# Far rows of two of four query tiles: indirect DMAs from DRAM and PE transposes in place of one-hot matmuls

## What was changed

`PICKED` is 2: tiles 0 and 1 (units 0 to 7) keep one-hots. For tiles 2 and 3 (units 8 to 15) the index lists stay on chip as integers in `slots`, transposed by DVE; the 96-wide rows are stored once per pass to DRAM (`table`), and POOL fetches 128 rows at a time with an indirect DMA, 8 per unit, 64 per pass: 20 are issued in bridge and 44 in attend. PE transposes a unit's eight [128, 96] blocks where it gathered before. Far scores of these units read the queries in place (8 columns instead of 40), and weighing reads the values straight from the fetched rows. POOL's `place_queries` (units 0 to 7 alone) moves to ACT, `norm_probs` and a memset move to DVE, ACT's `keep_values` remains for units 0 to 7, POOL's loops over single semaphores become range clears, and a reset of the fetches' semaphores is added at the start of a pass.

```diff
 # Signals
+        self.rows_stored = sem("rows_stored")
+        self.rows_landed = [sem(f"rows_landed{n}") for n in range(ROW_UNITS)]
...
 # project, SP
-            for i in range(TILES):
...
+            for i in range(PICKED):
+                sp.wait_ge(a.far_idx_kept, i + 1)
                 sp.dma_start(k.picks[tile(i), :], k.idx_h[:, i, :]).then_inc(a.far_idx_stored, 16)
-            sp.wait_ge(a.far_idx_stored, 16 * TILES)
+            sp.wait_ge(a.gk_soft, 1)
+            sp.dma_start(k.table[0:L, :].rearrange("(i p) c -> p i c", p=P), k.G).then_inc(a.rows_stored, 16)
+            sp.wait_ge(a.far_idx_stored, 16 * PICKED)
 # project, POOL
-            for s in a.of_attend + a.of_stores:
-                nc.gpsimd.sem_clear(s)
+            landed = a.rows_landed
+            nc.gpsimd.dma_reset(range(landed[0].num, landed[-1].num + 1))
+            nc.gpsimd.sem_clear(range(a.of_attend[0].num, a.of_stores[-1].num + 1))
 # project, DVE
                 else:
-                    ins = ve.tensor_copy(k.idx_h[:, i, :], idx_u[:, :])
+                    link(ve.tensor_copy(idx_f[:, :], idx_u[:, :]))
+                    link(ve.transpose(idx_s[:, :], idx_f[:, :]))
+                    ins = ve.tensor_copy(k.slots[:, i - PICKED, :], idx_s[:, :])
+PICKED = 2
+ROW_UNITS = 4 * (TILES - PICKED)
+BRIDGE_FETCHES = 20
 # bridge, POOL (the split into three bf16 parts is for tiles 0 and 1 alone)
+            pool.wait_ge(a.rows_stored, 16)
+            for f in range(BRIDGE_FETCHES):
+                k.fetch_rows(f)
 # attend, PE
+            def rows_T(n):
+                reg, r = gathered(n)
+                r.start(pe, f"g{n}", *copied(n))
+                pe.wait_ge(a.rows_landed[n - NEAR], 128)
+                for u in range(8):
+                    last = nc.tensor.transpose(reg[0:96, u // 4, (u % 4) * P:(u % 4 + 1) * P], k.rows[:, n - NEAR, u, :], C("ident"))
                 last.then_inc(r.full, 1)
...
+                        if n < NEAR:
+                            last = mm(reg[32 * g:32 * g + 32, u, :], keys[:, t, :], QX[:, n % 2, t, :], start=True, stop=True)
+                        else:
+                            last = mm(reg[32 * g:32 * g + 32, u, 0:HEADS], keys[:, GR * u + g, :], k.QS[:, :, at], start=True, stop=True)
...
-                        last = mm(octet_out(qd)[:, 32 * t8:32 * t8 + 32], V[:, i % 2, t, :],
+                        value = V[:, i, t, :] if i < PICKED else k.rows[:, OCT * i - NEAR + qd, t8, 64:96]
+                        last = mm(octet_out(qd)[:, 32 * t8:32 * t8 + 32], value,
...
-            gather(8)
+            rows_T(8)
             far_scores(6)
             probs_T(0)
...
 # attend, SP: load_idx(8) to load_idx(15) are gone
 # attend, POOL: place_queries and norm_probs are gone
-            for s in a.of_project + a.of_latents:
-                nc.gpsimd.sem_clear(s)
+            nc.gpsimd.sem_clear(range(a.of_project[0].num, a.of_latents[-1].num + 1))
+            for f in range(BRIDGE_FETCHES, 8 * ROW_UNITS):
+                k.fetch_rows(f)
 # attend, ACT
+            place_identity()
+            place_queries(0)
...
-            keep_values(8)
...
 # attend, DVE: one_hots(8) to one_hots(15) are gone
             recips(0)
+            norm_probs(0)
...
 # build
+        k.table = q_scratch.rearrange("a c h l -> (a c h l)").bitcast(F).rearrange("(t c) -> t c", c=96)
+        def fetch_rows(f):
+            n, u = f // 8, f % 8
+            at = 8 * (n % 4) + u
+            nc.gpsimd.indirect_dma_start(k.rows[:, n, u, :], None, k.table[0:L, :], bass.IndirectOffsetOnAxis(
+                ap=k.slots[:, n // 4, at:at + 1], axis=0)).then_inc(signals.rows_landed[n], 16)
```

More of the change, by code:

```diff
@@ L287, in __init__ @@
         self.out_stored1 = sem("out_stored1")
+        nums = [s.num for s in self.of_project + self.of_latents + self.of_attend + self.of_stores]
+        assert nums == list(range(nums[0], nums[-1] + 1))
 class Core:
@@ L313, in project @@
     score, best = sb("score", [P, 2, L]), sb("best", [P, FAR])
-    idx_u, idx_f = sb("idx_u", [P, FAR], U32), sb("idx_f", [P, FAR])
+    idx_u, idx_f, idx_s = sb("idx_u", [P, FAR], U32), sb("idx_f", [P, FAR]), sb("idx_s", [P, FAR])
     hT = sb("hT", [P, WIN + L])
@@ L971, in keep_indices @@
                     ins = ve.tensor_tensor(k.idx_h[:, i, :], idx_f[:, :], C("fill0"), ALU.add)
-                else:
-                    ins = ve.tensor_copy(k.idx_h[:, i, :], idx_u[:, :])
+                elif i < PICKED:
+                    ins = ve.tensor_copy(k.idx_h[:, i, :], idx_u[:, :])
+                else:
+                    link(ve.tensor_copy(idx_f[:, :], idx_u[:, :]))
+                    link(ve.transpose(idx_s[:, :], idx_f[:, :]))
+                    ins = ve.tensor_copy(k.slots[:, i - PICKED, :], idx_s[:, :])
                 if i < TILES - 1:
@@ L1415, in _ @@
         def _(pool):
-            rest = sb("rest", [P, TILES, 96])
-            nc.gpsimd.tensor_copy(k.G3[:, 0, :, :], k.G).then_inc(a.part_kept, 1)
+            rest, near = sb("rest", [P, PICKED, 96]), k.G[:, 0:PICKED, :]
+            nc.gpsimd.tensor_copy(k.G3[:, 0, :, :], near).then_inc(a.part_kept, 1)
             pool.wait_ge(a.part_kept, 1)
-            nc.gpsimd.tensor_tensor(rest[:, :, :], k.G, k.G3[:, 0, :, :], ALU.subtract).then_inc(a.part_kept, 1)
+            nc.gpsimd.tensor_tensor(rest[:, :, :], near, k.G3[:, 0, :, :], ALU.subtract).then_inc(a.part_kept, 1)
             pool.wait_ge(a.part_kept, 2)
@@ L1460, in attend @@
     UNITS = TILES * OCT
+    NEAR = PICKED * OCT
     UT = P // OCT
@@ L1463, in attend @@
     idxb = k.idxb
-    onehot = sb("onehot", [P, 2, TILES, UT * FAR], BF)
+    onehot = sb("onehot", [P, 2, PICKED, UT * FAR], BF)
     KF = sb("KF", [96, OCT, UT, FAR])
-    QX = sb("QX", [96, OCT, UT, NQ])
-    V = sb("V", [P, 2, 32, CKV])
+    QX = sb("QX", [96, 2, UT, NQ])
+    V = sb("V", [P, PICKED, 32, CKV])
     J = SLOTS + FAR
@@ L1513, in gather @@
             def gather(n):
-                i = n // OCT
                 reg, r = gathered(n)
@@ L1518, in gather @@
                 r.start(pe, f"g{n}", *copied(n))
+                i = n // OCT
                 for e in range(2):
@@ L1524, in gather @@
                                       start=(j == 0 and c == 0), stop=(j == tiles[-1] and c == 2))
+                last.then_inc(r.full, 1)
+            def rows_T(n):
[4 more added lines that the diff above has]
+                    last = nc.tensor.transpose(reg[0:96, u // 4, (u % 4) * P:(u % 4 + 1) * P], k.rows[:, n - NEAR, u, :], C("ident"))
                 last.then_inc(r.full, 1)
@@ L1542, in far_scores @@
                 pe.wait_ge(*ready)
-                pe.wait_ge(a.q_ready, n + 1)
+                if n < NEAR:
+                    pe.wait_ge(a.q_ready, n + 1)
                 for u in range(8):
                     for g in range(GR):
-                        t = 8 * g + u
-                        last = mm(reg[32 * g:32 * g + 32, u, :], keys[:, t, :], QX[:, n % OCT, t, :], start=True, stop=True)
+                        t, at = 8 * g + u, (n // OCT) * P + 32 * g + 8 * (n % OCT) + u
+                        if n < NEAR:
+                            last = mm(reg[32 * g:32 * g + 32, u, :], keys[:, t, :], QX[:, n % 2, t, :], start=True, stop=True)
+                        else:
+                            last = mm(reg[32 * g:32 * g + 32, u, 0:HEADS], keys[:, GR * u + g, :], k.QS[:, :, at], start=True, stop=True)
                 last.then_inc(r.full, 1)
@@ L1612, in _ @@
             far_scores(5)
-            gather(8)
+            rows_T(8)
             far_scores(6)
             probs_T(0)
-            gather(9)
+            rows_T(9)
             far_scores(7)
@@ L1619, in _ @@
             local_scores(2)
-            gather(10)
+            rows_T(10)
             far_scores(8)
             project_out(0)
-            gather(11)
+            rows_T(11)
             far_scores(9)
             turn_back(0)
-            gather(12)
+            rows_T(12)
             far_scores(10)
             probs_T(1)
-            gather(13)
+            rows_T(13)
             far_scores(11)
@@ L1632, in _ @@
             local_scores(3)
-            gather(14)
+            rows_T(14)
             far_scores(12)
             project_out(1)
-            gather(15)
+            rows_T(15)
             far_scores(13)
@@ L1671, in _ @@
             load_idx(7)
[L1672 to L1679, removed]
             store(0)
@@ L1728, in _, with place_identity, place_queries @@
             nc.scalar.preload_act_table_set("natural_log_exp_and_others")
+            def place_identity():
+                op(QX[:, :, :, HEADS:].rearrange("p o t c -> p (o t) c"),
+                   C("istack", 96).unsqueeze(1).broadcast_to([96, 2 * UT, CKV]), ACT.Copy)
+            def place_queries(n):
+                far_read(act, n - 2)
+                i, o = n // OCT, n % OCT
```

(48 more changed lines are left out.)

## The program it belongs to

```python
c_kv = x @ W_dkv
_, idx = jax.lax.top_k(I, 96)                      # local window first (inf), then far keys
key_c = (c_kv @ W_uk)[bi, idx]                     # gather by idx, per query
value = (c_kv @ W_uv)[bi, idx]
kr_sel = (x @ W_kr)[bi, idx]
key_r = _pope(kr_sel, angles_k)                    # rotated by rank in the list
scores = (einsum('bhld,bhlkd->bhlk', q_c, k_c) + einsum('bhld,blkd->bhlk', q_r, key_r)) * scale
attn = softmax(scores)
out = einsum('bhlk,bhlkd->bhld', attn, v)
```

## The kernel as it stood

| | |
|---|---|
| time, median of 3 runs | 1180.8 us (1176.49 to 1183.43) |
| profiled execution | 1172.82 us, span 1171.0 us |
| mean granted TensorE clock | 0.932 |
| PE busy | 941.4 us (80%) |
| DVE busy | 693.3 us (59%) |
| ACT busy | 522.4 us (45%) |
| POOL busy | 337.1 us (29%) |
| gather matmuls, L1523, x816 | 198.3 us |

### Profiler output for the unedited kernel

The page is one execution under the profiler, slowest core; times in us unless marked ns, Lnnn a source line. Parts: engine busy times, 40 slices in busy tenths (PEclk is TensorE's granted clock), DMA queues, the critical chain, the costliest instruction groups (busy, mean ns, idle before and its releaser), DMA issues. The chain is left out here.

```text
span 1171.0 us, 26922 instructions
## 1 busy us (share of the span) xinstructions
PE 941.4 (80%) x10820; PEld 519.2 (44%) x10820; DVE 693.3 (59%) x1347; ACT 522.4 (45%) x1500; POOL 337.1 (29%) x282
## 2 busy tenths in 40 slices
PE   4788978887598987798678898788858889778885
PEld 2253443555335353465434536255543443535553
DVE  2645865954362795685436398577444448758543
ACT  1365664233436475233425546513343655641334
POOL 0331740411032381321023166132103307504200
PEclk9999997998799998899789999889978999989997
DMA  7010003210000011321001000221000100032100
GB/s 291 1 33 10 20 25 81 75 40 5 8 22 13 9 25 37 91 56 32 4 8 33 1 19 16 71 84 44 17 6 5 33 10 19 25 75 70 38 16 6
DMA packets 51081, 43.05 MB, mean 37 GB/s; under 512 B 6080, under 2 KB 43456, under 8 KB 50624
## 3 DMA queue, kind: packets, MB, share of 16 engines
q1 hardware_dynamic: 50944, 41.16, 12.9%
HBM read 26.33 MB, written 1.18 MB: 23 GB/s over the span
## 5 line engine op out<-in xcount | busy, mean ns | idle before, releaser
L1523 PE MATMUL PS<-onehot,G 128*96 128x512 bf16 x816 | 198.3, 397 | 27.5 <-DVE onehot L1811 27.5
L1523 PEld LDWEIGHTS PS<-onehot,G 128*96 128x96 bf16 x816 | 100.3, 128 | 105.9 <-DVE onehot L1811 31.4
L1820 DVE TENSOR_TENSOR KF<-PS,rots 96x1024 f32<-96x1024 f32 x64 | 77.9, 1217 | 97.5 <-PE PS L1523 97.4
L1736 ACT ACTIVATE V<-PS 128x256 f32<-128x256 f32 x64 | 24.5, 383 | 210.9 <-PE PS L1547 210.8
L788 ACT ACTIVATE S<-PS,nmax 128x128 f32<-128x128 f32 x256 | 90.1, 397 | 7.7 <-DVE nmax L1026 7.5
L699 POOL TENSOR_TENSOR kN<-pa,pb 128x512 f32<-128x512 f32 x32 | 40.8, 1274 | 148.5 <-DVE pa L1009 148.5
L703 POOL TENSOR_TENSOR S<-S,rrec 128x1024 f32<-128x1024 f32 x32 | 60.7, 1898 | 63.2 <-DVE rrec L1031 63.2
L1702 POOL TENSOR_TENSOR SC<-SC,jrec 128x1280 f32<-128x1280 f32 x12 | 30.0, 2498 | 161.2 <-DVE jrec L1866 161.2
L433 PE MATMUL PS<-hT,wts 128*128 128x512 f32 x128 | 71.3, 640 | 5.1 <-ACT hT L766 4.0
L776 ACT ACTIVATE sq<-PS 128x512 f32<-128x512 f32 x64 | 38.1, 595 | 82.3 <-PE PS L434 61.7
L1698 POOL COPY QX<-QS 96x256 f32<-96x256 f32 x64 | 42.8, 691 | 90.9 <-PE PS L1547 90.9
(11 more groups left out here) (232 smaller groups left out, 1899.3 us busy)
## 6 DMA issues: line engine op xcount, KB each, us to landing
idxb<-idx_scratch SPq DMA_DIRECT2D x32, 256.0 KB, 3.3
xn<-idx_scratch SPq DMA_DIRECT2D x32, 256.0 KB, 3.4
v<-v SPq DMA_DIRECT2D x56, 128.0 KB, 2.3
QS<-qa SPq DMA_DIRECT2D x64, 64.0 KB, 2.0
consts<-consts_dram SPq DMA_DIRECT2D x1, 2691.5 KB, 9.1
wts<-weights_dram SPq DMA_DIRECT2D x1, 2560.0 KB, 19.2
QS<-q_loc SPq DMA_DIRECT2D x8, 256.0 KB, 3.5
x_next<-x_dram SPq DMA_DIRECT2D x5, 256.0 KB, 4.4
```

Source lines behind the costliest of these rows:

```text
L1523: last = mm(reg[0:96, e, :], k.G3[:, c, j, :], onehot[:, n % 2, j, e * 512:(e + 1) * 512], start=(j == 0 and c == 0), stop=(j == tiles[-1] ...
L1820: ve.tensor_tensor(keys, reg[0:96, :, :].rearrange("p a (t r) -> p (a t) r", r=FAR), k.rank_tab.unsqueeze(1).broadcast_to([96, UT, FAR]), ...
```

## Measured

New time over old: 0.9194, so faster.

The changed kernel takes 1084.48 us (median of 4 runs, 1083.68 to 1085.53) against 1179.16 us of the kernel before on the same chip: a ratio of 0.9194, 95% interval 0.9163 to 0.9226. The change saves 94.7 us, 23.7 us a pass.

A forecast was written before the change was run, and what follows sets the result against it. PE was taken to bound the kernel from 227 us of the first pass to tile 2's weighing at 296 us. Of 24 us leaving PE, 22 us a pass, 88 us in four passes, gave 1094 us, range 1062 to 1165 us.

The forecast's parts named there:

- PE bounds the far part: 24 us of matmuls leave it, the one-hot builds go as well, and 22 us a pass are left of that: First pass, 227 to 296 us: transposes replace 32.7 us of gathers, 8.5 us stay, 24 us leave PE; gain 22 us a pass.
- DVE's and ACT's chain then limits: Tiles 2 and 3 after the change: DVE's keys, 1.22 us a unit, and ACT's exponentials, 8 x 0.41 us and more a tile.
- A fetch costs a little over 1 us: POOL's fetches in bridge and attend: expected price of each, with no row pricing one, so that most of the gain arrives.
- The limit of 1.2 us for those of attend: Attend: the other 44 fetches must end by about 252 us, when the shortened schedule wants the last unit, 1.2 us each.
- 20 fetches have 28 us in bridge: Bridge: POOL is free from 171 us and attend begins at 199 us, which allows 1.4 us a fetch.
- Break-even near 1.5 us a fetch: Fetches in bridge and attend: the price at which the change gains nothing; 2 us each would give about 1260 us.
- a little: Start of blocks: what the range clears may add to the gain, with no size given.
- the total of 22 us a pass: Far part of attend: net gain expected from the 24 us leaving PE, 88 us in four passes.

## Afterwards

### Why the prediction was right, and where its terms were off

The main cause of the 94.7 us is that the far part of attend lost three works at once, of which the matmuls were the largest: gather matmuls on PE, one-hot builds on DVE, and ACT's copies of the values. Cut alone in the kernel before, the matmuls of units 8 to 15 gave 65.1 us (1176.8 to 1111.6 us), their one-hot builds alone 27.7 us, both together 92.4 us, and the copies of the values out of the far-score banks another 22.7 us on top (1084.4 to 1061.7 us). The three together are worth about 115 us. The changed kernel stands 22.8 us above that last run, which has no fetches: its project is 1.5 us a pass longer, its bridge 3.2 us and its attend 1.8 us, 26 us in four passes of the profiled executions. The fetches cost more than these 23 us, though: with half as many of them the changed kernel took 1049.7 us, 34.7 us less, and 12 us below the run without any. So the change also gains about 12 us or more that the three cuts do not show (they leave one one-hot build a unit in place, for instance), and the fetches take back about 35 us or more.

- "PE bounds the far part: 24 us of matmuls leave it, the one-hot builds go as well, and 22 us a pass are left of that": the size came out, the reason only in part. Both works cut together gave 23.1 us a pass, but the matmuls alone, cut to about the length of the transposes, 16.3 us and the builds alone 6.9 us, so PE and DVE bound the stretch together. With the matmuls cut alone PE's busy time in the first attend block fell by 16.5 us only, at a granted clock of 0.78 instead of 0.91, and PE still waited 7.4 us for one-hots.
- "DVE's and ACT's chain then limits": true in part. The copies of values belonged to this chain and were not in the sum: 5.7 us a pass. But the queue of fetches limits the changed kernel too: with half as many, attend is 6.1 us a pass shorter.
- "A fetch costs a little over 1 us": 1.25 us with its gap. No row had priced it, so this was a guess that came near. The limit of 1.2 us for those of attend was just missed: PE waited 2.76 us for the last unit in the first pass; with that unit moved later in PE's and DVE's order the kernel took 1074.7 us.
- "20 fetches have 28 us in bridge": the first is issued at 172.6 us, not 171, and the last ends at 200.0 us, and attend opens 3 us later. Bridge is 3.0 us longer a pass; with 16 fetches there it was 30.7 instead of 33.0 us, so 2.3 us of this are the queue's. With half as many fetches in all the kernel took 1049.7 us.
- Project grows by 1.7 us a pass, which was not foreseen. With the DVE steps that make offsets moved to bridge it fell to 131.6 us and the kernel to 1077.6 us.
- "Break-even near 1.5 us a fetch": with 80 instead of 64 fetches, which is 1.56 us per useful fetch, the kernel took 1162.3 us against 1178.8 us. On the line through this point and the changed kernel, break-even is at 1.63 us, an estimate.
- The range clears were put down as "a little". With single clears the changed kernel took 1100.9 us: 16.4 us hang on them, since 73 clears delay the queue of fetches by 5.1 us.

That the total of 22 us a pass came so near the measured 23.7 us is in part luck: the gains left out (the copies of values and the 12 us that the cuts do not show) and the costs left out (bridge, project, last unit) nearly cancel. What stays open is how much of what attend lost was saved by the normalisation on DVE (1.49 us an operation, 2.50 us on POOL before), by the 8 columns of far scores in place of 40, and by the builds that the cuts leave in; no run separates these.

### What to carry to other kernels

When a transfer replaces computation, price the issuing engine's queue, not the bytes: 64 fetches at 1.25 us each are 80 us of POOL in a pass of 262 us, and once that queue sets an end, everything ahead of it on that engine counts in full, semaphore clears and barriers too. A producer, its consumer and a side copy from the same bank can each hold one stretch, so cut each alone and all together before one of them is called the bound. Where a fixed program order makes an engine wait for the last transfer, moving that one use later wins time without a cheaper transfer: here it gave 9.8 us, and with 18 fetches in bridge and the offsets made there 24.7 us (1059.8 us), of the 34.7 us that half as many fetches gave.

### What the runs showed that was not expected

**DVE holds up POOL's fetches, and POOL's computations hold up DVE.** 218 of the 256 fetches of the profiled execution took at most 1.05 us, nearly all of those 0.94 to 0.95 us; 38 took up to 2.15 us. 29 of these 38 overlap a DVE tensor_tensor on two tensors in SBUF. From POOL's and DVE's timelines of the changed kernel:

```profile
186.89 0.95 POOL L2153 DMA_INDIRECT rows<-q_scratch,slots  x1 [0.31 <-issue]
188.15 1.97 POOL L2153 DMA_INDIRECT rows<-q_scratch,slots  x1 [0.30 <-issue]
190.42 0.95 POOL L2153 DMA_INDIRECT rows<-q_scratch,slots  x1 [0.30 <-issue]
```
```profile
188.08 1.22 DVE L1377 TENSOR_TENSOR prod<-soft,consts 128x1024 f32<-128x1024 f32 x1
```

The fetch issued 0.07 us into a DVE operation of 1.22 us took 1.02 us longer than its neighbours. All of these 29 were issued while such an operation was running, and were longer by what was left of it less about 0.13 us: 1.02 us with 1.15 us left, 0.68 us with 0.81 us left (at 194.17 us), 0.21 us with 0.34 us left (at 179.05 us). A fetch that was already running when such an operation began kept its 0.95 us, even one issued only 0.06 us before it (at 245.85 us), and the operation its usual length (1.49 us there). All 256 together took 19 us more than at 0.945 us each; what stretched the other nine is open. The Trainium skill, GPSIMD Engine Reference, section Key points, says that this engine shares its SBUF interfaces with VectorE, with contention when a DVE instruction has two SBUF inputs; the trace agrees, with these 29 fetches. No run took these DVE operations away, so the cause rests on these times.

The other way round it shows not at the fetches but at POOL's computations. In the second pass the small casts of the index lists on DVE ended when POOL's operation on two SBUF tensors did, first DVE, then POOL:

```profile
391.86 0.17 DVE L973 CAST idx_f<-idx_u 128x32 f32<-128x32 uint32 x1
...
413.27 1.16 DVE L979 CAST idx_f<-idx_u 128x32 f32<-128x32 uint32 x1
...
414.71 0.93 DVE L981 CAST slots<-idx_s 128x32 uint32<-128x32 f32 x1
```
```profile
412.31 2.08 POOL L680 TENSOR_TENSOR relu<-relu 128x896 f32<-128x896 f32 x1
414.47 1.13 POOL L683 TENSOR_TENSOR score<-relu 128x448 f32<-128x448 f32 x1
```

A cast of the same form took 0.17 us at 391.86 us, when POOL had been idle, and 1.16 us beside a POOL operation. This is the likely reason why so small a conversion lengthens project; in the kernel before, the single cast of this list took 1.17 us at this place too, and the change adds a transpose and a second cast.

**Landing is not the limit.** Of the run with half the fetches the trace gives 2.3, 2.5 and 4.5 us (least, median, most) from issue to landing. The Trainium skill, DMA: Bandwidth & Descriptors, section Anatomy of one DMA — SWDGE (gpsimd) path, gives 2.0 us plus the bytes over its rate for a DMA of this kind, by which 49,152 bytes would take 2.1 us (an estimate from that page); the trace is near it, 2.5 us in the median. But what counted was the 1.25 us from one issue to the next.

**The kernel before was slower in its later passes.** Windows of the attend block of its first and third pass, then of the changed kernel's (us, PE, PEld, DVE, ACT, POOL busy, granted clock, DMA share, GB/s):

```profile
199.00:317.80 118.80, 89.38 (x1748) 57.94 (x1748) 69.12 (x135) 40.40 (x152) 23.34 (x23) 0.91 0.13 38
...
762.70:887.20 124.50, 94.63 (x1748) 60.43 (x1748) 69.23 (x135) 40.39 (x152) 23.57 (x23) 0.87 0.13 36
```
```profile
203.00:298.70 95.70, 69.92 (x1668) 51.35 (x1669) 60.33 (x111) 43.08 (x153) 45.99 (x48) 0.84 0.19 47
...
728.30:823.30 95.00, 68.64 (x1668) 50.27 (x1668) 60.17 (x111) 43.46 (x153) 45.93 (x48) 0.84 0.19 48
```

With the same number of matmuls PE was busy 5.3 us longer in the third pass, at a granted clock of 0.87, than in the first, at 0.91, and the block took 5.7 us longer. The changed kernel has a lower clock in this block, 0.84, but its blocks differ by 1 us at most. So its gain from the start of attend to the next pass is 23.1 us in the first pass and 29.5 us in the third. What half the clock costs shows at the probability transposes of tiles 0 and 1 in its first pass, eight matmuls each: 1.06 us at a granted clock of 1.00 (2.4 GHz), 1.89 us at 0.53, near the level of 1.2 GHz:

```profile
233.50:234.70 1.20, 1.12 (x10) 1.15 (x11) 1.15 (x3) 0.00 (x0) 0.89 (x2) 1.00 0.18 41
248.80:250.80 2.00, 1.95 (x10) 1.95 (x11) 1.93 (x5) 0.00 (x0) 1.69 (x2) 0.53 0.22 49
```
